# An edge-attention and feed-forward kernel: three unrolled chunks ahead of the loop, the route transposed one projection later, scores scanned in PSUM, last-stage loads in ring slots

## The diff under test

Three chunks instead of two are unrolled ahead of the loop, which has 7 iterations instead of 8; the straight code behind it starts at chunk 24 instead of 26. ScalarE's copy of the scores to SBUF is gone: VectorE's scans and the subtraction read them in PSUM, and the small results that were written over them go to the next bank. The load of `x` for stage three is issued at the end of stage two, into slots of the `kv` ring that are free by then; the other loads of stage three get places in the ring as well, and the normed rows too. The route is transposed after `up(1)` instead of ahead of it, and group 2 is staged ahead of `up(1)`.

```diff
@@ -47,6 +47,7 @@
...
 RING = 3
+FIRST = 5
 
...
@@ -93,8 +94,12 @@
...
         c["acc"] = lasting("acc", [BN, NB, ACCW])
-        attend(nc, c, records, kv_rows)
-        feed_forward(nc, c, x, wr, br, w1, b1, w2, b2, route_dram, out)
+        c["ring"] = lasting("kv_ring", [128, RING * SC * KV])
+        c["x_again"] = c["ring"][:, NB * DIM:2 * NB * DIM].rearrange("p (b d) -> p b d", d=DIM)
+        c["x_cleared"] = keep.enter_context(nc.semaphore("x_cleared"))
+        c["x_loaded"] = [keep.enter_context(nc.semaphore(f"x_loaded{g}")) for g in range(2)]
+        attend(nc, c, x, records, kv_rows)
+        feed_forward(nc, c, wr, br, w1, b1, w2, b2, route_dram, out)
 
...
@@ -649,7 +654,7 @@
...
 
-def attend(nc, c, records, kv_rows):
+def attend(nc, c, x_in, records, kv_rows):
 
...
@@ -671,7 +676,7 @@
...
         rec, end_row, wstack = c["rec"], c["end_row"], c["wstack"]
-        kv = sb("kv", [128, RING, SC, KV])
+        kv = c["ring"][:].rearrange("p (u t d) -> p u t d", u=RING, t=SC)
         onehot = sb("onehot", [128, RING, SC, BN])
...
@@ -685,7 +690,6 @@
...
         W = PT * 128
-        scores = sb("score_rows", [128, W])
         changes = sb("changes", [128, W + 1])
...
@@ -785,19 +789,20 @@
...
 
-        LOOPS = (NSC - 4) // RING
-        AFTER = 2 + LOOPS * RING
+        FIRST_CHUNKS = 3
+        LOOPS = (NSC - 2 - FIRST_CHUNKS) // RING
+        AFTER = FIRST_CHUNKS + LOOPS * RING
 
...
                 step(-1, -1, RING - 1, b)
-            for n in range(2):
+            for n in range(FIRST_CHUNKS):
                 for b in range(NBATCH):
-                    step(n, 0, n, b)
+                    step(n, n // RING, n % RING, b)
             with eng.Fori(0, LOOPS) as it:
...
                     for b in range(NBATCH):
-                        step(it * RING + (u + 2), it + (u + 2) // RING, (u + 2) % RING, b)
+                        step(it * RING + (u + FIRST_CHUNKS), it + (u + FIRST_CHUNKS) // RING, (u + FIRST_CHUNKS) % RING, b)
             for s in range(AFTER * NBATCH, TOTAL + ADD_LAG):
...
@@ -853,6 +858,14 @@
...
 
+            sp.wait_ge(weighted_ready, (NSC - 1) * NBATCH + RING * NBATCH)
+            x = c["x_again"]
+            x_rows = x_in[0:(NB - 1) * BN].rearrange("(b p) d -> p b d", p=BN)
+            sp.dma_start(x[:, 0:FIRST, :], x_rows[:, 0:FIRST, :]).then_inc(c["x_loaded"][0], 16)
+            sp.dma_start(x[:, FIRST:NB - 1, :], x_rows[:, FIRST:NB - 1, :]).then_inc(c["x_loaded"][1], 16)
+            sp.wait_ge(c["x_cleared"], 1)
+            sp.dma_start(x[0:LAST, NB - 1, :], x_in[(NB - 1) * BN:NODES]).then_inc(c["x_loaded"][1], 16)
+
         @block.gpsimd
...
@@ -872,6 +885,8 @@
...
             all_chunks(pool, chunk)
+            pool.wait_ge(weighted_ready, (NSC - 1) * NBATCH + RING * NBATCH)
+            nc.gpsimd.memset(c["x_again"][:, NB - 1, :], 0.0).then_inc(c["x_cleared"], 1)
 
...
@@ -891,7 +906,6 @@
...
                     act.wait_ge(shifted_ready, m + 1)
-                    nc.scalar.activation(scores[:], P_max[:, 0:W], ACT.Copy)
                     nc.scalar.activation(changes[:, 1:W], P_max[:, W + 1:2 * W], ACT.Abs, scale=BIG).then_inc(rows_ready, 1)
...
@@ -1003,7 +1017,7 @@
...
                 dve.wait_ge(rows_ready, m + 1)
-                counted(nc.vector.tensor_tensor_scan(run[:, 0], changes[:, 0:W], scores[:], BIG, ALU.add, ALU.min))
+                counted(nc.vector.tensor_tensor_scan(run[:, 0], changes[:, 0:W], P_max[:, 0:W], BIG, ALU.add, ALU.min))
 
...
@@ -1017,8 +1031,8 @@
...
                 after(m, 3)
-                counted(nc.vector.tensor_tensor_scan(chain_f[:, 1:PARTS + 1], pen[:, 0], P_max[0:HEADS, PARTS:2 * PARTS], chain_f[:, 0:1], ALU.add, ALU.min))
-                counted(nc.vector.tensor_tensor_scan(chain_b[:, ::-1], pen[:, 1, ::-1], P_max[0:HEADS, 0:PARTS][:, ::-1], BIG, ALU.add, ALU.min))
+                counted(nc.vector.tensor_tensor_scan(chain_f[:, 1:PARTS + 1], pen[:, 0], P_max[0:HEADS, W + PARTS:W + 2 * PARTS], chain_f[:, 0:1], ALU.add, ALU.min))
+                counted(nc.vector.tensor_tensor_scan(chain_b[:, ::-1], pen[:, 1, ::-1], P_max[0:HEADS, W:W + PARTS][:, ::-1], BIG, ALU.add, ALU.min))
                 after(m, 5)
...
@@ -1027,16 +1041,16 @@
...
                 dve.wait_ge(carry_spread, m + 1)
-                counted(nc.vector.tensor_tensor(carry_parts[:], part_of[:], P_max[:, 2 * PARTS:4 * PARTS].rearrange("p (j k) -> p j k", k=PARTS), ALU.mult))
+                counted(nc.vector.tensor_tensor(carry_parts[:], part_of[:], P_max[:, W + 2 * PARTS:W + 4 * PARTS].rearrange("p (j k) -> p j k", k=PARTS), ALU.mult))
                 after(m, 9)
...
                 after(m, 10)
-                counted(nc.vector.tensor_tensor_scan(run[:, 2], changes[:, 0:W], scores[:], carry[:, 0:1], ALU.add, ALU.min))
+                counted(nc.vector.tensor_tensor_scan(run[:, 2], changes[:, 0:W], P_max[:, 0:W], carry[:, 0:1], ALU.add, ALU.min))
                 after(m, 11)
...
                 dve.wait_ge(exp_ready, m + 1)
-                nc.vector.tensor_tensor(shifted[:, 0:W], scores[:], run[:, 3], ALU.subtract)
+                nc.vector.tensor_tensor(shifted[:, 0:W], P_max[:, 0:W], run[:, 3], ALU.subtract)
 
...
@@ -1163,7 +1177,7 @@
...
                     pe.wait_ge(rows_ready, m + 1)
-                    nc.tensor.matmul(P_max[0:HEADS, 0:2 * PARTS], head_of[:], end_values[:].rearrange("p j k -> p (j k)"), start=True, stop=True).then_inc(ends_gathered, 1)
+                    nc.tensor.matmul(P_max[0:HEADS, W:W + 2 * PARTS], head_of[:], end_values[:].rearrange("p j k -> p (j k)"), start=True, stop=True).then_inc(ends_gathered, 1)
                 B, g, rg, pg, bb = batch(n, cyc, p, b, 1)
...
@@ -1175,7 +1189,7 @@
...
                     pe.wait_ge(max_step, m * MAX_STEPS + 7)
-                    nc.tensor.matmul(P_max[:, 2 * PARTS:4 * PARTS], heads_wide[:].rearrange("h k g -> h (k g)"), carry_heads[:].rearrange("h j k -> h (j k)"), start=True, stop=True).then_inc(carry_spread, 1)
+                    nc.tensor.matmul(P_max[:, W + 2 * PARTS:W + 4 * PARTS], heads_wide[:].rearrange("h k g -> h (k g)"), carry_heads[:].rearrange("h j k -> h (j k)"), start=True, stop=True).then_inc(carry_spread, 1)
                 if b == 2 and exists(m, NSC):
...
@@ -1220,7 +1234,7 @@
...
 
-def feed_forward(nc, c, x_in, wr, br, w1, b1, w2, b2, route_dram, out):
+def feed_forward(nc, c, wr, br, w1, b1, w2, b2, route_dram, out):
 
...
@@ -1239,21 +1253,21 @@
...
         acc, ident, below = c["acc"], c["ident"], c["below"]
-        x = sb("x_again", [BN, NB, DIM])
+        x = c["x_again"]
         y = acc
         compared = c["q"][:].rearrange("p b j d -> p (b j d)").bitcast(F32)[:, 0:NP]
-        w1_sb = sb("w1_sb", [128, 2, HIDDEN])
-        w2_sb = sb("w2_sb", [128, FC, DIM])
+        w1_sb = c["ring"][:, 2 * NB * DIM:2 * NB * DIM + 2 * HIDDEN].rearrange("p (k n) -> p k n", n=HIDDEN)
+        w2_sb = c["ring"][:, 2 * NB * DIM + 2 * HIDDEN:2 * NB * DIM + 2 * HIDDEN + FC * DIM].rearrange("p (f n) -> p f n", n=DIM)
         b1_sb = sb("b1_sb", [128, FC])
-        b2_sb = sb("b2_sb", [BN, DIM])
-        wr_sb = sb("wr_sb", [BN, DIM])
+        left = 2 * NB * DIM + 2 * HIDDEN + FC * DIM
+        b2_sb, wr_sb = c["ring"][:, left:left + DIM], c["ring"][:, left + DIM:left + 2 * DIM]
         br_sb = sb("br_sb", [BN, 1])
...
         spread = sb("ff_spread", [BN, 3, NB])
-        normed = sb("ff_normed", [BN, NB, DIM])
+        normed = c["ring"][:, 0:NB * DIM].rearrange("p (b d) -> p b d", d=DIM)
         normed_t = sb("ff_normed_t", [128, 2, NP])
...
@@ -1271,8 +1285,7 @@
...
         loaded = sem("loaded")
-        x_cleared = sem("x_cleared")
-        x_loaded = [sem(f"x_loaded{g}") for g in range(2)]
+        x_loaded = c["x_loaded"]
         inverse_step = sem("inverse_step")
...
@@ -1302,19 +1315,12 @@
...
         def _(sp):
-            x_rows = x_in[0:(NB - 1) * BN].rearrange("(b p) d -> p b d", p=BN)
-            sp.dma_start(x[:, 0:GB, :], x_rows[:, 0:GB, :]).then_inc(x_loaded[0], 16)
-            for g in range(1, NG):
-                whole = min((g + 1) * GB, NB - 1)
-                sp.dma_start(x[:, g * GB:whole, :], x_rows[:, g * GB:whole, :]).then_inc(x_loaded[1], 16)
-            sp.wait_ge(x_cleared, 1)
-            sp.dma_start(x[0:LAST, NB - 1, :], x_in[(NB - 1) * BN:NODES]).then_inc(x_loaded[1], 16)
-            sp.dma_start(wr_sb[:], wr.rearrange("d a -> a d").broadcast_to([BN, DIM])).then_inc(loaded, 16)
-            sp.dma_start(br_sb[:], br.rearrange("(a n) -> a n", a=1).broadcast_to([BN, 1])).then_inc(loaded, 16)
             sp.dma_start(w1_sb[:], w1.rearrange("(k p) n -> p k n", p=128)).then_inc(loaded, 16)
...
             sp.dma_start(w2_sb[:], w2.rearrange("(f p) n -> p f n", p=128)).then_inc(loaded, 16)
+            sp.dma_start(wr_sb[:], wr.rearrange("d a -> a d").broadcast_to([BN, DIM])).then_inc(loaded, 16)
```

(32 more changed lines are left out.)

## The program it belongs to

```python
n = layernorm(x)                                   # 3125 x 256
q, k, v = split(n @ Wqkv + bqkv)                   # 128, 128, 256 columns
qe = q[src] * 8**-0.5 + (edge_attr @ Wq_rpe + bq_rpe)
ke = k[dst] + (edge_attr @ Wk_rpe + bk_rpe)
compat = (qe * ke).sum(over the 8 features of a head)        # 50000 x 16
attn = segment_softmax(compat, src)                # max, exp, sum per source node
x = x + segment_sum(v[dst] * attn, src)
n = layernorm(x)
route = n @ wr + br                                # one weight per node
y = gelu(n @ w1 + b1) @ w2 + b2                    # hidden 1024
x = x + n + where(route is among the 1561 largest, y * route, 0)
```

## Baseline

| | |
|---|---|
| median of 3 runs | 1464.4 us (1455.29 to 1465.89) |
| the profiled execution, own time | 1453.85 us |
| its span | 1452.1 us |
| TensorE busy | 1198.9 us (83%) |
| VectorE busy | 1071.1 us (74%) |
| ScalarE busy | 666.9 us (46%) |
| GpSimd busy | 811.5 us (56%) |
| mean granted TensorE clock | 0.827 |

### One profiled run, no edit

How to read it: one execution, slowest core, us unless ns; L and a number is a source line. 1 busy time by engine, 2 the same in 40 slices (tenths; PEclk the granted TensorE clock), 3 DMA queues, 4 the chain that set the end, 5 groups by cost and what they waited for, 6 DMA issues and landing times. The chain is left out here.

```text
span 1452.1 us, 31310 instructions
## 1 busy us (share of the span) xinstructions
PE 1198.9 (83%) x8087; PEld 958.7 (66%) x8087; DVE 1071.1 (74%) x3296; ACT 666.9 (46%) x1720; POOL 811.5 (56%) x850
## 2 busy tenths in 40 slices
PE   5678787778878884489898989998999997489997
PEld 5566676566666663367676777776777775367776
DVE  9576667666766674358787878778787888779993
ACT  0222322223222321567677767677776772333332
POOL 0077777777777777677776767676666740000000
PEclk9955555665555555689999999999999999699999
DMA  9310111011101110777776777776767790510002
GB/s 208 103 36 29 35 35 35 29 35 35 34 29 35 35 34 31 205 220 215 207 215 182 213 189 205 192 210 191 206 186 208 188 144 1 154 35 11 0 0 89
DMA packets 149260, 161.37 MB, mean 111 GB/s; under 512 B 77542, under 2 KB 126262, under 8 KB 148934
## 3 DMA queue, kind: packets, MB, share of 16 engines
q0 software_dynamic: 40704, 98.60, 25.1%
q1 hardware_dynamic: 104590, 57.69, 14.5%
q10 hardware_dynamic: 3896, 4.37, 1.2%
HBM read 117.02 MB, written 23.43 MB: 97 GB/s over the span
## 5 line engine op out<-in xcount | busy, mean ns | idle before, releaser
L869 POOL DMA_INDIRECT kv<-kv_rows,rec x440 | 424.8, 965 | 180.2 <-issue 129.4
L441 POOL DMA_INDIRECT edge_records<-record,slot x392 | 383.5, 978 | 140.9 <-issue 131.6
L1143 PE MATMUL ps_z<-weighted,onehot 128*128 128x272 f32 x880 | 248.9, 407 | 31.4 <-DVE acc L1069 30.9
L1143 PEld LDWEIGHTS ps_z<-weighted,onehot 128*128 128x128 f32 x880 | 160.5, 193 | 61.6 <-DVE acc L1069 28.8
L633 PEld LDWEIGHTS ps_a<-running,low_rows 128*128 128x128 f32 x784 | 148.1, 286 | 32.9 <-issue 32.9
L633 PE MATMUL ps_a<-running,low_rows 128*128 128x25 f32 x784 | 146.5, 346 | 9.9 <-issue 9.8
L1069 DVE TENSOR_TENSOR acc<-acc,ps_z 128x272 f32 x220 | 94.7, 430 | 65.0 <-issue 37.5
L916 ACT ACTIVATE distance<-iota_row,rec 128x128 f32<-128x128 f32 x440 | 139.3, 390 | 0.3 <-DMA rec<-edge_records 0.3
L1076 DVE TENSOR_TENSOR weighted<-kv,ps_weights 128x1024 f32<-128x1024 f32 x110 | 133.4, 1212 | 3.3 <-ACT weights L922 3.3
L623 PE MATMUL ps_a<-ident_bf,low_b 128*128 128x128 bf16 x392 | 92.4, 288 | 35.8 <-DVE same_before L546 35.8
L1202 PE MATMUL ps_qk<-kv,ident 128*128 128x256 f32 x440 | 118.7, 394 | 3.3 <-DMA kv<-kv_rows,rec 3.3
(11 more groups left out here) (222 smaller groups left out, 2257.6 us busy)
## 6 DMA issues: line engine op xcount, KB each, us to landing
q_pair<-q_sb SPq DMA_DIRECT2D x220, 96.0 KB
rec<-edge_records SPq DMA_DIRECT2D x28, 480.0 KB, 6.1
kv<-kv_rows,rec POOLq DMA_INDIRECT x440
edge_records<-record,slot POOLq DMA_INDIRECT x392, 2.2
kv_rows<-kv_out SPq DMA_DIRECT2D x25, 192.0 KB
x_sb<-in_x_dram ACTq DMA_DIRECT2D x1, 3072.0 KB
attr_sb<-in_edge_attr_dram SPq DMA_DIRECT2D x1, 2646.0 KB
x_again<-in_x_dram SPq DMA_DIRECT2D x4, 640.0 KB, 4.4
```

Source lines behind the costliest of these rows:

```text
L441: nc.gpsimd.indirect_dma_start(out=records, out_offset=bass.IndirectOffsetOnAxis(ap=slot[:, u, k:k + 1], axis=0), in_=record[:, u, k, :], ...
L869: nc.gpsimd.indirect_dma_start(out=kv[:, u, t, :], out_offset=None, in_=kv_rows, in_offset=bass.IndirectOffsetOnAxis(ap=rec[:, u, t, DST:D ...
L1143: last = nc.tensor.matmul(bank(pz, bz, k), onehot[:, pz, bz * BATCH + 2 * k + t], weighted[:, bz % 2, 2 * k + t].rearrange("p h d -> p (h ...
```

## Measured

The edit saved 2.7% of the run time.

The changed kernel takes 1421.7 us (median of 4 runs, 1421.35 to 1423.48) against 1462.3 us: a ratio of 0.9731, 95% interval 0.9691 to 0.9770. That is 40.6 us less by the medians, and 32.1 us less by the two profiled executions, whose spans are 1452.1 and 1420.0 us; the profiled execution of before is the fastest of its kernel, and why its other executions are up to 12 us longer is not shown.

The account below looks back on a forecast made before the run. TensorE was taken as busy some 92% of the attention stage, with VectorE ending the kernel. Loop turn -4, scores copy -3 and last stage -6 sum to -13 us: 1464.4 to about 1451 us, range 1439 to 1462.

Parts of the forecast that it names:

- One iteration less takes away one such turn: -4 us: Attention loop: VectorE stands 4.62 us at each turn, making the chunk about 4 us longer; one turn fewer gives -4 us.
- The copy of the scores: Attention stage: dropping ScalarE's 0.38 us copy from a short chain TensorE just meets saves 0.1 us a chunk, -3 us.
- VectorE reads PSUM at no price: Attention stage: VectorE reads scores in PSUM without visible price, judged from its accumulation, 0.44 us for 272 columns.
- The last stage: Last stage: VectorE's end comes 8 us earlier, bunched stores give back about 2 us, leaving -6 us.
- The wait for x: Last stage: the wait of 3.38 us for x goes.
- The first projection of group 1: Last stage: up(1), moved ahead of the route, starts at 1291.6 instead of 1301.3 and takes 17.2 us, not 19.3.
- the ranks: Last stage: the route is copied only after up(1), so the ranks start at 1317, 8 us later.
- its last sum: Last stage: VectorE, not TensorE, ends the kernel, its sums through at 1437 against 1445.6, giving -8 us.
- the bunched stores: End of last stage: all stores pressed into the last 10 to 15 us give back about 2 us.
- The other side: Rival: longer straight code stalls three or four times 4.6 us, late ranks and stores eat the rest; about 1467 us.

## Afterwards

### Why the prediction was wrong

**The main cause.** The gain comes mostly from stalls of VectorE at the turns of the attention loop. In the kernel before, VectorE stood 4.5 to 5.1 us at each of 7 turns, and the chunk with the turn got 3.3 to 4.1 us longer, 24.4 us in the profiled execution; in the changed kernel no turn stalls. The third unrolled chunk did this not by being unrolled but by moving VectorE's loop from instruction 389 of its program to 463. With nothing but 74 one-element memsets ahead of the loop, whose output nothing reads and which move the loop by the same amount, the old kernel fell from 1464.5 to 1436.9 us; the changed kernel with two unrolled chunks again, loop at 389, rose from 1421.7 to 1450.7 us; with memsets that moved its loop to 517 or 645 the stalls were back as well, at 1444.2 and 1447.7 us (one run each).

The stall is a fetch of VectorE's own instructions. An instruction queue, q14, moved 54 packets of 8.1 KB before, 20 to 22 in all kernels without the stalls and 52 to 55 in those with them. Before, five of them follow each turn, spread over the iteration, and one starts within each stall, 1.8 to 2.6 us after the branch; VectorE's next instruction follows 3.8 to 4.5 us after the branch. In the changed kernel the queue moved no packet between 715 and 1110 us, and the next instruction follows after 0.3 us. Why the place decides can be read from when the packets start: in the stalling kernels VectorE passes block borders about 128 instructions apart, after some 30, 158 and 289 of the loop's 310 instructions, so that the loop lies in four blocks; 74 instructions further on it lies in three. Three blocks evidently stay at hand across the turn, as no packet is moved there, and of four the first has to be fetched again. Only these two positions relative to the borders were tried, so how many blocks the engine keeps is inferred and not tested by itself. In words of the Trainium skill, "Runtime: NRT & Kernel Launch", section "Instruction fetch mechanics": a taken branch whose target isn't in the window of pages that the engine holds makes it fetch the page first. The runs agree with that, with a packet in each stall. That page of the Trainium skill gives the blocks 16 KiB, 256 instructions; here the place repeats after 128 instructions and the packets have 8.1 KB, and the measurement decides for VectorE.

**The step that failed: "One iteration less takes away one such turn: -4 us".** The prediction saw the stall in one row of VectorE's timeline (4.62 us), priced it at about 4 us a turn (3.5 in the profile), and took it for a property of every turn. It was a property of the loop's place in VectorE's program, so the change took away all seven, not one. That is 24.4 us in place of 4, and it puts the time below the range of 1439 to 1462 us.

**The copy of the scores: the mechanism was right, the size was off.** The prediction counted 0.1 us a chunk, -3 us. The chunks came 0.3 us closer on average, and with the copy put back into the changed kernel it took 7.1 us more, 1428.8 us. The copy held ScalarE for 0.29 us ahead of its next instruction (from 911.75 to 912.04 us in the trace of before), and nearly all of that shows up in the distance of the chunks, so it lay in the chain that TensorE waits for. That VectorE reads PSUM at no price here was right: the first scan takes 680 ns from PSUM and took 684 ns from SBUF, the subtraction 425 ns both times.

**A loss that was not foreseen, at the start of the attention stage.** The first chunk's scores come at 630.1 us, not at 624.2. The granted clock of TensorE was 0.50, the lower level of 1.2 GHz, from 600 to 630 us, where it was 0.74 in that stretch before. From 560 to 600 us TensorE was about equally busy in both, 11.1 us at 0.54 and 11.4 us at 0.50. In all eight kernels the low clock (0.50 to 0.52, against 0.73 to 0.75) goes with the changed ring, loads and last stage, whatever their copy or loop; part is won back in the next chunk (20.2 us, against 22.0). What holds the clock down there was not tried.

**The last stage: forecast well but for one term.** The wait for x, 3.4 us, went. The first projection of group 1 was expected 9.7 us earlier in the stage and came 8.3 us earlier, 17.4 us long instead of 19.3. The route's copy falls behind it, and the ranks start 10.1 us later in the stage, where 8 were forecast. VectorE, not TensorE, now ends the kernel, 4.3 us behind it; its last sum comes 6.7 us earlier in the stage, where 8 were forecast. The stage got 6.7 us shorter, and 6 were forecast. Of its terms only one did not come: the bunched stores were to give back 2 us, yet from the last sum to the end it is 6.5 us in both kernels.

**The other side.** The prediction named as its rival that the longer straight code stalls for its instructions too. Between 620 and 1190 us that came only as idle stretches of up to 1.4 us, 6.4 us in total on VectorE.

**The sum** of the profiled executions: stalls -24.4, last stage -6.7, and about -1.0 for the rest of the attention stage, where the closer chunks (some -7) are nearly eaten by the later start (+5.9) and a slightly longer end. Together -32.1 us. By the medians the change is worth 8.5 us more, 40.6; of that the loop at its old place took back 29.0 and the copy 7.1, which leaves 4.5 us for all else.

### What to carry to other kernels

When an engine idles for several microseconds at each turn of a hardware loop with nothing released to it, look at the instruction queues on the page, compare their packets with the number of turns, and ask in which stretches the packets were moved. Such a stall can hang on where the loop lies in that engine's program: move it by a few dozen instructions that do nothing of use before crediting or blaming an edit, since any edit ahead of a loop can bring or take away such stalls. A change that unrolls, adds or drops instructions should then be compared at an equal place of the loop.

### What the runs showed of the hardware

- Packets of the queue that goes with VectorE's stalls (q14) carry 8.1 KB, those of the other instruction queue (q8) 16.4 KB. A loop of 310 instructions on VectorE cost 5 packets an iteration and 4.5 to 6.3 us of idle time a turn when it started at 389, 517 or 645, and neither at 463. A turn without a fetch takes 0.3 us from the branch to the next instruction.
- ScalarE and GpSimd showed no such idle stretch at the turns (between 620 and 1190 us ScalarE's longest "issue" was 0.4 us and GpSimd's 1.3 us, before and after), though the third unrolled chunk moved ScalarE's loop too, which has 230 instructions before and 227 after.
- Reading the scores in PSUM rather than SBUF cost VectorE's scans nothing (680 against 684 ns for 256 columns).
